# Pairwise interaction tower: GpSimd folds more rounds, a fourth slot for weights, a later load of the first layer's weights

### What does this kernel compute?

```
e = stack([tbl_f[ids[:, f]] for f in range(40)], axis=1)      # (2048, 40, 64)
z = einsum('bie,fie,bif->bi', e[:, row], param, e[:, col])    # (2048, 780)
h = concatenate([z, dense_ctx], axis=1)                       # (2048, 796)
h = maximum(h @ W_top1 + b_top1, 0)                           # 796 -> 512
h = maximum(h @ W_top2 + b_top2, 0)                           # 512 -> 256
y = h @ W_top3                                                # 256 -> 1
```

### What was edited?

GpSimd now adds every third round of four jobs whose first job lies ahead of job 98, in quarters 2 to 4 (7 rounds each, 21 in all), besides the 7 that it already added in the last quarter. Each of its two adds is put right behind the two products that it takes, so one comes after the second job of the round and one after the fourth. There are four slots for chunks of weights, not three; `y_row` is now a row of `h2`, and the wait for its store moves ahead of the next write of `h2`. The first layer's weights and the other constants of the MLP are loaded at job 72 of the first quarter, not at job 18.

```diff
-W_SLOTS = 3
+W_SLOTS = 4
@@ added_by
     if i % 3 == 2:
-        return "pool" if t == QUARTERS - 1 and first > START[7] - 3 else None
+        return "pool" if t == QUARTERS - 1 or t > 0 and first < START[7] else None
     return "dma"
+HALF_END = {(t, jobs[1]): r for (t, r), jobs in ROUND_JOBS.items() if len(jobs) == 4}
@@ build
-        y_row = sb("y_row", [1, QB])
+        y_row = h2[0:1, 0, :]
@@ sync
-                if j == START[3]:
+                if j == START[6]:
                     sp.dma_start(w1_sb[:], w1).then_inc(mlp_weights_loaded, DMA)
@@ gpsimd
+            def add_pair(fold, k):
+                low, high = (t * JOBS + m for m in ROUND_JOBS[fold][2 * k:2 * k + 2])
+                pool.wait_ge(prod_ready, high + 1)
+                return nc.gpsimd.tensor_tensor(prod[:, PROD_SLOT[low], :, :], prod[:, PROD_SLOT[low], :, :],
+                                               prod[:, PROD_SLOT[high], :, :], ALU.add)
...
+                fold = t, HALF_END.get((t, n))
+                if fold in FOLD_POOL:
+                    add_pair(fold, 0)
                 fold = t, ROUND_END.get((t, n))
-                if fold in FOLD_DMA or fold in FOLD_POOL:
+                if fold in FOLD_POOL:
+                    add_pair(fold, 1).then_inc(pool_folded, 1)
+                elif fold in FOLD_DMA:
                     pool.wait_ge(prod_ready, j + 1)
...
-                elif fold in FOLD_POOL:
-                    for k in range(2):
-                        add = nc.gpsimd.tensor_tensor(prod[:, low + k, :, :], prod[:, low + k, :, :],
-                                                      prod[:, high + k, :, :], ALU.add)
-                    add.then_inc(pool_folded, 1)
```

More of the change, by code:

```diff
@@ L402, in _ @@
                 t, n = divmod(j, JOBS)
+                fold = t, HALF_END.get((t, n))
+                if fold in FOLD_POOL:
+                    add_pair(fold, 0)
                 fold = t, ROUND_END.get((t, n))
-                if fold in FOLD_DMA or fold in FOLD_POOL:
+                if fold in FOLD_POOL:
+                    add_pair(fold, 1).then_inc(pool_folded, 1)
+                elif fold in FOLD_DMA:
                     pool.wait_ge(prod_ready, j + 1)
                     low, high = (PROD_SLOT[t * JOBS + m] for m in ROUND_JOBS[fold][:2])
-                if fold in FOLD_DMA:
                     nc.gpsimd.dma_start(prod[:, low:low + 2, :, :], prod[:, high:high + 2, :, :], accum_op=ALU.add
                                         ).then_inc(folded[FOLD_DMA[fold] % FOLD_SEMS], DMA)
-                elif fold in FOLD_POOL:
-                    for k in range(2):
-                        add = nc.gpsimd.tensor_tensor(prod[:, low + k, :, :], prod[:, low + k, :, :],
-                                                      prod[:, high + k, :, :], ALU.add)
-                    add.then_inc(pool_folded, 1)
         @block.scalar
@@ L435, in relu_h2 @@
                 act.wait_ge(x_ready, x_number["h2", t, m] + 1)
+                if m == 0 and t > 0:
+                    act.wait_ge(y_stored, t * DMA)
                 nc.scalar.activation(h2[:, m, :], x_ps[:], ACT.Relu, bias=b2_sb[:, m:m + 1]).then_inc(x_taken, 1)
@@ L439, in copy_y @@
                 act.wait_ge(x_ready, x_number["y", t, 0] + 1)
-                if t > 0:
-                    act.wait_ge(y_stored, t * DMA)
-                nc.scalar.activation(y_row[:], x_ps[0:1, :], ACT.Copy).then_inc(x_taken, 1)
+                nc.scalar.activation(y_row, x_ps[0:1, :], ACT.Copy).then_inc(x_taken, 1)
                 act.wait_ge(x_taken, x_number["y", t, 0] + 1)
-                act.dma_start(out[:, t * QB:t * QB + QB], y_row[:]).then_inc(y_stored, DMA)
+                act.dma_start(out[:, t * QB:t * QB + QB], y_row).then_inc(y_stored, DMA)
             def copy_z(t, b):
@@ L477, in _ @@
                                      ).then_inc(tail_taken, 1)
+            act.wait_ge(y_stored, (QUARTERS - 1) * DMA)
             for m in range(H2 // P):
@@ L482, in _ @@
             act.wait_ge(tail_ready, H1 // P + H2 // P + 1)
-            act.wait_ge(y_stored, (QUARTERS - 1) * DMA)
-            nc.scalar.activation(y_row[:], x_ps[0:1, :], ACT.Copy).then_inc(y_copied, 1)
+            nc.scalar.activation(y_row, x_ps[0:1, :], ACT.Copy).then_inc(y_copied, 1)
             act.wait_ge(y_copied, 1)
-            act.dma_start(out[:, (QUARTERS - 1) * QB:], y_row[:]).then_inc(y_stored, DMA)
+            act.dma_start(out[:, (QUARTERS - 1) * QB:], y_row).then_inc(y_stored, DMA)
             act.wait_ge(y_stored, QUARTERS * DMA)
```

### Where does the old version spend its time?

One profiled execution on the slowest core, in us unless ns is written; L12 is line 12 of the kernel. 1 busy time (PEld: TensorE's weight loads), 2 busy tenths in 40 slices (PEclk: granted clock), 3 DMA queues, 4 the chain that ended last, 5 costly groups with the idle time before them and its releaser, 6 DMA issues.

```text
span 1271.8 us, 15044 instructions
## 1 busy us (share of the span) xinstructions
PE 1215.7 (96%) x6016; PEld 427.9 (34%) x6016; DVE 934.5 (73%) x840; ACT 84.6 (7%) x137; POOL 758.4 (60%) x767
## 2 busy tenths in 40 slices
PE   1579999999999999999999999999999999999999
PEld 0233333333333333333333333333333333333333
DVE  0357788888855688899874678898884568899970
ACT  0000000000110000000010000000010000000001
POOL 6777766677643567777753357777763355774420
PEclk9889999999999999999999999999999999999999
DMA  3243369998954879998975579999995477998840
GB/s 85 72 154 84 90 150 209 221 205 193 214 130 102 176 174 212 218 208 189 220 181 123 127 151 213 212 209 205 199 211 124 109 175 167 214 198 202 188 106 0
DMA packets 74684, 210.56 MB, mean 166 GB/s; under 512 B 20020, under 2 KB 20404, under 8 KB 60536
## 3 DMA queue, kind: packets, MB, share of 16 engines
q0 software_dynamic: 36176, 135.31, 54.6%
q1 hardware_dynamic: 38304, 74.15, 18.3%
q10 hardware_dynamic: 136, 0.14, 0.0%
HBM read 76.35 MB, written 0.01 MB: 60 GB/s over the span
## 4 chain that ended last, share of the span: by engine, by line
PE 85%; POOL 6%; DMA 4%; issue 2%; DVE 2%; SPq 0%; ACT 0%; DVEq 0%; POOLq 0%
PE u L551 49%; PE z_ps L577 19%; PE x_ps L588 6%; POOL nat L391 6%; PE x_ps L530 3%; PE u L546 3%; DMA w_sb<-in_w_chunks 2%; PE u L588 2%; DVE prod L507 2%; PE x_ps L594 2%; DMA prod<-prod 1%; PE u L553 1%; DMA nat<-in_tbl,ids_sb 1%; PE u L645 1%; PE x_ps L600 0%
## 5 line engine op out<-in xcount | busy, mean ns | idle before, releaser
L507 DVE TENSOR_TENSOR prod<-u,emb_t 128x1024 f32<-128x1024 f32 x720 | 834.6, 1217 | 223.0 <-PE u L553 216.3
L551 PE MATMUL u<-q_sb,w_sb 64*128 64x512 f32 x1520 | 736.8, 614 | 9.9 <-ACT q_sb L428 6.9
L553 PE MATMUL u<-q_sb,w_sb 64*128 64x512 f32 x1520 | 737.4, 614 | 0.0
L391 POOL DMA_INDIRECT nat<-in_tbl,ids_sb x640 | 619.7, 968 | 197.1 <-issue 193.7
L551 PEld LDWEIGHTS u<-q_sb,w_sb 64*128 64x128 f32 x1520 | 261.6, 188 | 422.8 <-issue 253.4
L577 PE MATMUL z_ps<-prod,four 128*32 128x512 f32 x1952 | 272.1, 600 | 2.6 <-DVE prod L518 1.5
L553 PEld LDWEIGHTS u<-q_sb,w_sb 64*128 64x128 f32 x1520 | 261.4, 188 | 0.0
L408 POOL DMA_DIRECT2D prod<-prod x109 | 105.9, 972 | 243.3 <-DVE prod L507 224.1
L577 PEld LDWEIGHTS z_ps<-prod,four 128*32 128x32 f32 x1952 | 52.7, 108 | 171.4 <-issue 101.6
L530 PE MATMUL x_ps<-ident,nat 128*128 128x128 f32 x320 | 54.8, 296 | 41.4 <-DMA nat<-in_tbl,ids_sb 41.4
L428 ACT ACTIVATE q_sb<-x_ps 128x512 f32<-128x512 f32 x80 | 47.9, 598 | 637.5 <-PE x_ps L530 615.2
(11 more groups left out here) (24 smaller groups left out, 136.7 us busy)
## 6 DMA issues: line engine op xcount, KB each, us to landing
prod<-prod POOLq DMA_DIRECT2D x109, 1024.0 KB, 8.3
w_sb<-in_w_chunks SPq DMA_DIRECT2D x160, 320.0 KB
emb_t<-q_sb SPq DMA_DIRECT2D x288, 64.0 KB
nat<-in_tbl,ids_sb POOLq DMA_INDIRECT x640
w_sb<-in_w SPq DMA_DIRECT2D x1, 1792.0 KB, 7.8
w_sb<-in_w SPq DMA_DIRECT2D x1, 512.0 KB, 8.1
ids_sb<-in_ids SPq DMA_DIRECT2D x1, 240.0 KB, 4.8
z_t<-in_dense_t ACTq DMA_DIRECT2D x4, 32.0 KB, 1.9
```

What stands on the lines that cost most here:

```text
L391: nc.gpsimd.indirect_dma_start(out=nat[:, g % NAT_SLOTS, b, f, :], out_offset=None, in_=tables[2 * p + f], in_offset=bass.IndirectOffsetOn ...
L507: nc.vector.tensor_tensor(prod[:, slot, :, :], u[:, j % U_SLOTS, :, :], emb_t[:, g, half:half + 1, :].to_broadcast([P, 2, QB]), ALU.mult). ...
L551: nc.tensor.matmul(u[:, j % U_SLOTS, 0, :], w[0:E, :], q_sb[0:E, q_slot(t, p), :], start=True, stop=True)
L553: nc.tensor.matmul(u[:, j % U_SLOTS, 1, :], w[E:P, :], q_sb[E:P, q_slot(t, p), :], start=True, stop=True).then_inc(u_ready, 1)
```

### How long did it take before?

| | |
|---|---|
| median of 3 runs | 1275.23 us (1274.71 to 1276.0) |
| the profiled execution's own time | 1273.62 us |
| its span | 1271.8 us |
| TensorE busy | 1215.7 us (96%) |
| VectorE busy | 934.5 us (73%) |
| GpSimd busy | 758.4 us (60%) |
| chain that ended last | TensorE 85%, GpSimd 6%, DMA 4% |
| sums over partitions with `four` (L577) | 1952 matmuls, 272.1 us busy |
| multiplies into `prod` (L507) | 720, mean 1217 ns |
| gathers issued by GpSimd (L391) | 640, mean 968 ns |
| adds by GpSimd (L412) | 14, mean 2358 ns |
| TensorE waiting for a chunk of weights (L551) | 2.7 us in 3 waits |

### What happened to the run time?

Slower: a run takes 0.91% more time than it did.

The changed kernel takes 1287.29 us (median of 4 runs, 1286.17 to 1288.7) against 1275.62 us before in the same session: the ratio is 1.0091, with a 95% interval of 1.0074 to 1.0109. It is 0.9% slower, where 1256 us was forecast. The profiled execution has a span of 1285.7 us.

A forecast was written before the change was run, and what follows sets the result against it. The prediction took TensorE, busy 96% of the span, to set the time where the change acts. It summed 1275.2 - 15.4 (folded rounds) - 3 (later load) - 1 (fourth slot) to about 1256 us, range 1251 to 1266.

The forecast's parts named there:

- What a folded round frees: TensorE, 21 rounds GpSimd takes over: 8 matmuls (1.06 us) instead of 16 (1.92 us), freeing 0.86 us each, 18.1 in all.
- I count 85% of the gain: Between jobs without MLP work or transposes, VectorE's 1.14 us a job partly limits TensorE, so 15.4 of 18.1 us return.
- So the adds fit: GpSimd, first half of a quarter: 33 us of adds against 50.9 us waiting for products in 160 us; some lag left.
- The way to a slower kernel: Adds delay GpSimd's gathers and folds; TensorE waits 1.1 us more at each of 21 rounds, loads give nothing: about 1280 us.
- The adds do not slow VectorE: Beside an add of the last quarter, six VectorE multiplies took 6.88 us, 1.15 each.
- The loads: First quarter: weights at job 72 let a 6.94 us gather land 3 to 4 us sooner; fourth slot saves 1 us.

### Why was the prediction wrong?

**The cause.** The change puts more work on GpSimd than it can do in jobs 54 to 105 of quarters 2 to 4, behind the MLP of the quarter before. There it issues gathers and accumulating DMAs in program order with the adds. Between the fold of jobs 50 to 53 and that of jobs 102 to 105 of the second quarter it had 10.1 us to spare in the kernel before, and eight adds take 19.2. It fell behind, folds were issued up to 8 us late (the one of 507.91 us at 515.78), and TensorE, the engine that sets the time, waited for them 23.0 us in all, against 1.1 before. The waits are spread over the three quarters (8.3 us from 320 to 620 us, 7.5 up to 940, 7.1 behind), as the adds are. With half of the gathers of fields 24 to 39 left out in those quarters and all adds at full length the kernel took 1253.4 us; without the adds, and with the same gathers left out, 1271.5. So the adds are worth 18.1 us when GpSimd has the time for them. At full gathers they cost: 1289.3 us with the adds alone against 1275.9 before.

**What a folded round frees: right.** The forecast took 0.86 us from each of 21 rounds, 18.1 us. That is what the pair of runs just named shows.

**"I count 85% of the gain" for a limit at VectorE: wrong, in the other direction.** TensorE runs at 0.86 us a job in bursts and VectorE at 1.14, but with the transposes, the sums and the MLP between the bursts VectorE was not a limit that cost time: with the adds and fewer gathers TensorE was busy for all of the 76 us from 440 to 516, VectorE for 70.4. All 18.1 us came back once GpSimd was relieved.

**"So the adds fit": this is the step that failed.** The forecast set 33 us of adds for half a quarter against 50.9 us of waits for products between 300 and 460 us. The price of the adds was about right (2.40 us each, 2.35 counted). But 46.9 of the 50.9 us lie ahead of the fold at 442 us, most of them in the jobs where the MLP of the quarter before slows all other work, as the waits of 11.37 and 5.98 us before the folds at 411 and 431 us; behind the fold at 442 come 4.05 us more. The stretch ends near job 62, ahead of three of the seven rounds, and up to the fold at 512.8 us it is followed by no more than 3.03, 1.23 and 1.82 us. Spare time early in a quarter can't be saved for later, as a fold or an add cannot run before its products exist. The sum over the half hid the stretch in which it is short. The run with adds only in rounds that begin ahead of job 50, three of seven per quarter, took 1264.8 us, with 0.6 us of waits for folds.

**The way to a slower kernel was named, and given too little weight.** The forecast put 1280 us on GpSimd holding up the folds and gathers behind the adds, and a chance of 0.03 on any slower kernel. This is what happened with the folds, at 1287.3 us; the waits for gathers hardly grew (42.1 us against 41.4). Its 23 us of added waits at the 21 rounds were near the mark: the waits for folds grew by 21.9. What it lacked was the longer matmuls. Two traces say how it adds up: with the adds cut to 32 columns, same order and waits, the span was 1251.5 us with TensorE busy 1197.7, in the changed kernel 1285.7 and 1207.5. So 24.4 of the 34.2 us are idle time of TensorE, nearly all of it the 24.8 us of waits for folds and products ahead of sums, and 9.8 us are matmuls that ran longer. Some of these ran at a low clock: behind a wait of 3.42 us eight matmuls took 1.93 us, elsewhere 1.06. The forecast had nothing for that; how much of the 9.8 us is the clock was not told apart. The Trainium skill, TensorE: Matmul & The Clock Gate, Part 1, says that the throttled clock is the default and that activity releases it. The trace agrees: behind the idle 3.42 us the granted clock was 0.50 from 506 to 508 us, and 1.00 from 508 to 512, with TensorE busy again.

**The adds do not slow VectorE: right.** Its multiplies have a mean of 1218 ns, before 1217. The Trainium skill, GPSIMD Engine Reference, section Specifications, has the two engines share their interfaces to SBUF, with contention for VectorE's instructions that have two SBUF inputs or run in a 2-port perf mode. These multiplies read one input from PSUM, so they are not of the first kind, and their mean agrees.

**The loads: right in sign, too large.** The forecast had 3 us for the later load of the first layer's weights and 1 us for the fourth slot. Both together, without the adds, gave 2.7 us (1273.2 against 1275.9). The three waits for a chunk of weights are gone. At the start TensorE's wait of 3.67 us for the gather that took 6.94 us to land is gone, but a wait of 4.50 us at 120 us came in its place, for a gather that GpSimd has not issued earlier than before. So the forecast's 3 us for this step do not show in the profile of the changed kernel, where the first quarter's sums even come 1.5 us later (147.39 against 145.86 us). Where the 2.7 us come from, and how they divide between the two edits, stays open.

**Rivals that fell.** That the slot or the load slowed the kernel: they gave 2.7 us. That the add's wait in the middle of a round holds up the gathers: with short adds and the same waits the kernel took 1254.0 us. That long adds disturb SBUF or the folds' transfers: with full adds and fewer gathers it took 1253.4 us. The median landing of a fold is 8.6 us against 8.3 before, little beside an issue that comes 6 to 8 us late. Single folds do land later, the slowest after 13.3 us against 10.0; what part of the 23.0 us of waits is due to that was not told apart.

### What carries over to other kernels?

An engine that is busy 60% over the span may have no room in the stretch where you want to use it: add up its work between two events that it cannot run ahead of, and compare it with the spare time between the same two. An in-order engine that also issues DMAs delays every transfer behind its arithmetic, so give it arithmetic only where its waits are long (here: beside the MLP), and price a late transfer with the wait and the slow clock behind it. A saving at the start is worth only as much as the next thing that comes at a fixed time allows.

### What did the runs show of the hardware?

- GpSimd's work that counts as busy is not all that it spends: between two gathers 0.30 us pass, so in the changed kernel, behind the MLP of the second quarter, 41 gathers take 40.1 + 11.4 us. With 19.2 us of adds and 9.0 of folds this fills the 78.6 us from the first of nine folds to the last without a wait for products.
- An add of 128x32 elements took 291 ns on GpSimd, one of 128x1024 takes 2400.
- Behind the wait of 3.42 us eight matmuls of TensorE took 1.93 us and not 1.06, and the first product after them 1.22 us where one takes 0.59: this wait cost about a microsecond beyond itself. The granted clock was 0.50 from 506 to 508 us. At the start it was 0.83 over the 10 us around the wait of 4.50 us, and before, over the 10 us behind a wait of 3.67.
- For an accumulating DMA, the row on GpSimd's timeline (0.99 us) is only the issue; the sum that needs it can start some 8.6 us after (the median). The Trainium skill, Perfetto Trace Analysis, section DMA Instruction — SWDGE (GPSIMD), says the same: the profiler's end for such a DMA is when its descriptors are generated, not when the data has moved.
